# A vision transformer on one core: the order of five engines within a step of attention, and who starts the transfer of the maxima

## What was changed

Every engine's list of calls within a step of the attention phases is put in another order, and the DMA of the maxima is started by ScalarE, right behind its copy into `mT`, instead of by SyncE. No computation is added or taken away.

```diff
         @block.sync
-            def maxima(i, g):
-                if i is not None:
-                    sp.wait_ge(mt_done, image(i, g) + 1)
-                    sp.dma_start(QT[i % RING][SK:SK + MROWS, :, g * TOK:(g + 1) * TOK], mT[:, g]).then_inc(mrows_in[g], 16)
                 next_tile(0)
                 residuals(v)
+                keep(tile_at(s, 0))
+                next_tile(1)
                 stack(i, 0, HI)
-                maxima(o, 1)
-                keep(tile_at(s, 0))
+                stack(i, 0, MID)
                 stack(i, 1, HI)
-                next_tile(1)
-                stack(i, 0, MID)
-                store(v, 0)
                 keep(tile_at(s, 1))
-                stack(i, 1, MID)
                 stack(i, 0, LO)
                 next_tile(2)
+                stack(i, 1, MID)
+                store(v, 0)
+                stack(i, 1, LO)
                 next_tile(3)
-                stack(i, 1, LO)
-                maxima(m, 0)
                 keep(tile_at(s, 2))
         @block.gpsimd
                 third_part(i, 0)
                 deviation(tile_at(s, 1))
+                maxima(m, 0)
                 third_part(i, 1)
                 gather_ahead(2)
-                maxima(m, 0)
         @block.scalar
             def maxima(i, g):
...
                     nc.scalar.copy(mT[:, g, 0:T1], m_bank[:, P:TOK]).then_inc(mt_done, 1)
+                    act.wait_ge(mt_done, n + 1)
+                    nc.scalar.dma_start(QT[i % RING][SK:SK + MROWS, :, g * TOK:(g + 1) * TOK], mT[:, g]).then_inc(mrows_in[g], 16)
...
+                first_part_of_tile(tile_at(s, 2))
+                exponentials(o, 14)
                 normalized(o, 0)
                 value(i, 1)
-                exponentials(o, 14)
-                first_part_of_tile(tile_at(s, 2))
                 exponentials(o, 15)
         @block.vector
+                maximum(m, 0)
                 rotate(i, 0)
-                maximum(m, 0)
+                maximum(m, 1)
                 rotate(i, 1)
...
                 residual(v, 1)
-                maximum(m, 13)
+                second_part_of_tile(tile_at(s, 2))
                 maximum(m, 14)
                 statistics(tile_at(s, 3))
                 maximum(m, 15)
-                second_part_of_tile(tile_at(s, 2))
         @block.tensor
+                both(0)
                 project_qk(i, 0)
-                both(0)
+                both(1)
                 project_qk(i, 1)
-                both(1)
+                both(2)
                 embedding(tile_at(s, 0))
-                both(2)
+                both(3)
                 project_qk(i, 2)
-                both(3)
+                both(4)
+                transpose_maxima(o, 1)
                 project_qk(i, 3)
-                transpose_maxima(o, 1)
-                both(4)
+                both(5)
                 weigh_values(v, 1)
-                both(5)
-                transpose_tile(tile_at(s, 0), i)
-                transpose_outputs(v, 1)
                 both(6)
                 embedding(tile_at(s, 1))
                 both(7)
+                transpose_outputs(v, 1)
+                transpose_tile(tile_at(s, 0), i)
+                both(8)
                 project_output(v, 0)
+                both(9)
                 transpose_normalized(v, 1)
-                both(8)
                 project_v(i, 0)
-                both(9)
-                weigh_values(o, 0)
                 both(10)
                 embedding(tile_at(s, 2))
+                weigh_values(o, 0)
                 transpose_tile(tile_at(s, 1), i)
                 both(11)
                 transpose_maxima(m, 0)
+                both(12)
                 transpose_outputs(o, 0)
-                both(12)
+                both(13)
                 project_output(v, 1)
-                both(13)
+                transpose_tile(tile_at(s, 2), i)
+                both(14)
                 transpose_normalized(o, 0)
                 project_v(i, 1)
-                both(14)
+                both(15)
                 embedding(tile_at(s, 3))
-                both(15)
-                transpose_tile(tile_at(s, 2), i)
                 transpose_tile(tile_at(s, 3), i)
```

More of the change, by code:

```diff
@@ L415, in _ @@
                 maxima(o, 1)
+                gather_ahead(0)
                 rotated(i, 0)
-                gather_ahead(0)
                 deviation(tile_at(s, 0))
+                gather_ahead(1)
                 rotated(i, 1)
-                gather_ahead(1)
                 third_part(i, 0)
                 deviation(tile_at(s, 1))
+                maxima(m, 0)
                 third_part(i, 1)
                 gather_ahead(2)
-                maxima(m, 0)
                 deviation(tile_at(s, 2))
@@ L512, in _ @@
                 i, m, o, v = (pair(s, stage) for stage in (PR, M, O, Y))
+                exponentials(o, 0)
                 first_part_of(i, 0)
-                exponentials(o, 0)
+                exponentials(o, 1)
                 first_part_of(i, 1)
-                exponentials(o, 1)
                 exponentials(o, 2)
+                exponentials(o, 3)
                 first_part_of(i, 2)
+                maxima(o, 1)
                 first_part(i, 0)
-                exponentials(o, 3)
+                exponentials(o, 4)
                 first_part_of(i, 3)
-                maxima(o, 1)
-                exponentials(o, 4)
                 exponentials(o, 5)
                 outputs(v, 1)
+                second_part(i, 0)
+                exponentials(o, 6)
+                exponentials(o, 7)
+                first_part(i, 1)
                 first_part_of_tile(tile_at(s, 0))
[L527 to L531, removed]
                 exponentials(o, 8)
                 second_part(i, 1)
+                exponentials(o, 9)
+                normalized(v, 1)
                 value(i, 0)
-                exponentials(o, 9)
                 exponentials(o, 10)
@@ L659, in _ @@
                 i, m, o, v = (pair(s, stage) for stage in (PR, M, O, Y))
+                maximum(m, 0)
                 rotate(i, 0)
-                maximum(m, 0)
+                maximum(m, 1)
                 rotate(i, 1)
+                maximum(m, 2)
                 statistics(tile_at(s, 0))
-                maximum(m, 1)
-                maximum(m, 2)
+                maximum(m, 3)
                 rotate(i, 2)
+                maximum(m, 4)
+                rotate(i, 3)
                 normalize(tile_at(s, 0))
-                maximum(m, 3)
-                rotate(i, 3)
+                maximum(m, 5)
                 without_first(i, 0)
-                maximum(m, 4)
-                maximum(m, 5)
-                second_part_of_tile(tile_at(s, 0))
                 maximum(m, 6)
@@ L676, in _ @@
                 divide(v, 1)
+                maximum(m, 7)
                 without_first(i, 1)
-                maximum(m, 7)
+                second_part_of_tile(tile_at(s, 0))
+                maximum(m, 8)
                 residual(v, 0)
-                maximum(m, 8)
                 normalize(tile_at(s, 1))
@@ L684, in _ @@
                 statistics(tile_at(s, 2))
+                maximum(m, 11)
                 second_part_of_tile(tile_at(s, 1))
-                maximum(m, 11)
                 normalize(tile_at(s, 2))
@@ L689, in _ @@
                 divide(o, 0)
+                maximum(m, 13)
                 residual(v, 1)
-                maximum(m, 13)
+                second_part_of_tile(tile_at(s, 2))
                 maximum(m, 14)
```

## The program it belongs to

```python
h = tok(x, W, b); h = concat([cls_tok, h], axis=1)
h = h + attn0(layernorm(h))      # rotary q and k, causal softmax, output projection
h = h + experts(layernorm(h))    # 4 experts, the best one for each token, gelu
h = h + attn1(layernorm(h))      # the same attention without the rotation
h = h + ffn(layernorm(h))        # w0, new_gelu, w1
```

## Where the time went without the edit

| | before |
|---|---|
| median of 3 runs | 3668.33 us |
| the profiled execution | 3664.86 us (span 3663.0 us) |
| TensorE busy, weight loads | 2995.6 us (82%), 2620.4 us |
| VectorE, ScalarE, GpSimd busy | 1906.8, 1329.6, 962.1 us |
| 100 to 1300 us (a0): TensorE busy, granted clock | 973.83 of 1200 us, 0.91 |
| 2250 to 3250 us (a1): TensorE busy, granted clock | 816.95 of 1000 us, 0.94 |
| DMA share and rate, a0 and a1 | 0.58 and 103 GB/s, 0.51 and 100 GB/s |

### Its profile

The page is one execution under the profiler, slowest core; times in us unless marked ns, Lnnn a source line. Parts: engine busy times, 40 slices in busy tenths (PEclk is TensorE's granted clock), DMA queues, the critical chain, the costliest instruction groups (busy, mean ns, idle before and its releaser), DMA issues. The chain is left out here.

```text
span 3663.0 us, 73550 instructions
## 1 busy us (share of the span) xinstructions
PE 2995.6 (82%) x27030; PEld 2620.4 (72%) x27030; DVE 1906.8 (52%) x4983; ACT 1329.6 (36%) x2996; POOL 962.1 (26%) x1645
## 2 busy tenths in 40 slices
PE   4688888878887886849999748887888888859999
PEld 3576676766676765749999726666766666659999
DVE  3555565555565654743333246555565665544443
ACT  1333333333333332123333214444444444423333
POOL 3322232322322223740000133333333333100000
PEclk8899999998999996559999859998999999979999
DMA  3555555665555634321121145555555555311111
GB/s 106 93 102 111 102 106 99 105 111 99 98 108 101 109 66 145 112 80 56 58 60 53 53 76 100 102 103 101 101 103 103 107 107 104 69 54 53 45 52 39
DMA packets 378801, 325.18 MB, mean 89 GB/s; under 512 B 51203, under 2 KB 360867, under 8 KB 378499
## 3 DMA queue, kind: packets, MB, share of 16 engines
q1 hardware_dynamic: 369026, 301.78, 40.8%
q0 software_dynamic: 9472, 19.38, 1.9%
HBM read 131.36 MB, written 71.66 MB: 55 GB/s over the span
## 5 line engine op out<-in xcount | busy, mean ns | idle before, releaser
L633 DVE TENSOR_REDUCE a_mx<-a_ps_b 128x2 f32<-128x394 f32 (+1 forms) x1024 | 573.1, 566 | 520.4 <-PE a_ps_b L719 516.7
L445 ACT ACTIVATE a_probs<-a_ps_c 128x394 f32<-128x394 f32 (+1 forms) x1024 | 515.2, 504 | 798.6 <-PE a_ps_c L719 795.4
L714 PE MATMUL a_ps_c<-a_QT,a_KT 99*128 99x197 bf16 (+1 forms) x3072 | 374.0, 232 | 151.3 <-DMA a_QT<-a_mT 150.9
L759 PE MATMUL a_ps_work<-a_xs,a_wqk 128*96 128x394 f32 x1280 | 343.2, 406 | 156.5 <-DVE a_xs L598 95.0
L714 PE MATMUL a_ps_b<-a_KT,a_QT 96*128 96x197 bf16 (+1 forms) x3072 | 370.5, 231 | 24.5 <-DMA a_KT<-a_parts 19.3
L759 PEld LDWEIGHTS a_ps_work<-a_xs,a_wqk 128*96 128x96 f32 x1280 | 222.5, 189 | 226.5 <-DVE a_xs L598 110.5
L714 PEld LDWEIGHTS a_ps_c<-a_QT,a_KT 99*128 99x128 bf16 (+1 forms) x3072 | 209.4, 109 | 242.7 <-DMA a_QT<-a_mT 167.3
L387 POOL TENSOR_TENSOR a_parts<-a_rest,a_parts 96x788 bf16<-96x788 f32 x128 | 205.7, 1607 | 441.1 <-ACT a_parts L469 441.1
L719 PE MATMUL a_ps_b<-a_mask_q,a_ident_b 128*128 128x256 bf16 (+1 forms) x1024 | 311.4, 304 | 0.0
L719 PE MATMUL a_ps_c<-a_mask_k,a_ident_b 128*128 128x256 bf16 (+1 forms) x1024 | 311.0, 304 | 0.0
L714 PEld LDWEIGHTS a_ps_b<-a_KT,a_QT 96*128 96x128 bf16 (+1 forms) x3072 | 250.2, 110 | 65.8 <-DMA a_KT<-a_parts 20.2
(11 more groups left out here) (182 smaller groups left out, 5396.7 us busy)
## 6 DMA issues: line engine op xcount, KB each, us to landing
a_QT<-a_parts SPq DMA_DIRECT2D x768, 73.9 KB
a_KT<-a_parts SPq DMA_DIRECT2D x768, 73.9 KB
a_patches<-in_patches SPq DMA_DIRECT2D x99, 480.0 KB, 8.6
h_attn<-a_y SPq DMA_DIRECT2D x128, 96.0 KB
e_x<-sorted_x SPq DMA_DIRECT2D x37, 288.0 KB, 2.7
sorted_y<-e_y SPq DMA_DIRECT2D x37, 288.0 KB
f_h<-h_attn SPq DMA_DIRECT2D x33, 288.0 KB, 3.0
h_embed<-a_h SPq DMA_DIRECT2D x98, 96.0 KB, 7.1
```

What stands on the lines that cost most here:

```text
L445: nc.scalar.activation(dst[:, heads[0]:heads[0] + n], ps_c[k % 2][0:size, 0:n * width].rearrange("p (h q) -> p h q", h=n), ACT.Exp, scale= ...
L633: nc.vector.tensor_reduce(mx[0:size, g, t, heads[0]:heads[0] + n], ps_b[k % 2][0:size, 0:n * width].rearrange("p (h q) -> p h q", h=n), AX ...
L714: mm(bank[0:l1 - l0, n * width:(n + 1) * width], left[0:depth, hd, at + l0:at + l1], right[0:depth, hd, at + r0:at + r1], start=(n == 0), ...
L759: last = mm(ps_work[0:KC, 0:G], wqk[:, ws, c * KC:(c + 1) * KC].bitcast(F32R), xs[:, x, at:at + G].bitcast(F32R), start=(n == 0), stop=(n ...
```

## A guess before measuring

TensorE, nearly always working in both attention phases, was taken as the bound, with waits mostly at a step's start. Gains of 85 + 45 + 27 less 30 made 127 us, so about 3541 us, between 3440 and 3660 us.

## On the chip

New time over old: 1.0328, so slower.

The changed kernel takes 3786.93 us (median of 4 runs, 3784.22 to 3788.75) where the kernel before, run beside it, took 3666.31 us: a ratio of 1.0328, with a 95% interval of 1.031 to 1.0346, or 121 us more. The profiled execution took 3788.75 us, its span is 3786.9 us.

A forecast was written before the change was run, and what follows sets the result against it.

The forecast's parts named there:

- The split of the last tile: TensorE at a step's start in both attention phases: third tile's transpose moved earlier removes nearly all of 85 us of waiting.
- A third of the waits for the maxima: TensorE's waits for maxima to land in QT, 113.0 us in a0 and 20.5 in a1: a third, 45 us, is won.
- Fewer gaps: Slow projections after TensorE's waits: half of 0.86 us comes back in each of 64 steps, 27 us won.
- Some 30 us for new waits: Both attention phases: 30 us given back for new waits, since chains between engines are only shifted.
- The way to the other side: Step openings in a0: last stack lands no earlier, projection falls behind the wait; 64 us lost, about 3732 us; slower: 0.15.

## Looking back

### Why the prediction was wrong

The prediction gave 3541 us, faster, and named the mechanism of the loss only as its rival. The measured time is 3786.93 us against 3666.31 us before.

- *The split of the last tile is ready when the next step begins, 85 us won.* Right as a mechanism: in 100 to 1300 us that wait fell from 43.6 to 0.9 us. But a wait that is removed is worth its time only if nothing else ends at the same place. Here the landing of the stacks did: before the change the scores that open a step began only 0.95 us (a0) and 2.0 us (a1) after the last stack had landed. With the rest of a step as it was, all waits ahead of them together could thus give some 32 x 0.95 + 32 x 2.0 = 94 us, an estimate from these means, and not the 130 us that the prediction counted for two of them.
- *A third of the waits for the maxima, 45 us, is won.* Wrong. After the change TensorE waited 80.8 us in a0 and 50.8 us in a1 for the maxima, in stretches of 1200 and 1000 us, together 131.6 us where it was 133.5 us before, and besides 119.1 and 121.0 us for the last stack of k. With the transfer alone moved to ScalarE in the kernel before, the wait for the maxima in a0 fell from 113.0 to 22.0 us and 64.6 us came up behind it as a wait for the last stack.
- *Fewer gaps give 27 us by the clock.* The sign was wrong, since the gaps grew. The granted clock fell from 0.94 to 0.88 in a1 and from 0.91 to 0.89 in a0, and the four projections of q and k in a step took 5.7 and 5.8 us (a0, a1) where they took 5.4 and 5.2 us, some 30 us more in 64 steps.
- *Some 30 us for new waits, since chains between engines are only shifted.* This is the step that failed. The chain is a loop: the first scores of a step need the last stack of the step before; behind them now came the first projection, then ScalarE's casts into bf16 parts, then the 24 stacks (the DMAs that put these parts into QT and KT), and the last of these is what the next step opens with. What is added to a loop is paid in every step: the steps grew by 36 us in a0 and 86 us in a1, and the gains ahead of the loop did not come at all.
- *The way to the other side: the last stack lands no earlier, the projection falls behind the wait, and a0 loses 64 us.* The mechanism was right, the place and size were not: a step of a0 grew by 1.1 us and one of a1 by 2.7 us, 36 and 86 us in 32 steps each. The waits of a1 looked small, but its step had only those 2.0 us of slack.

The main cause of the 121 us is the new order at the opening of a step on TensorE, ScalarE and VectorE (scores ahead of projections), together with SyncE's new list, and most of it lies in a1. There a step took 33.1 us before and 35.8 us after; with SyncE's old list put back alone 33.6 us (the kernel 1.0218 times the time before, where the change took 1.0328), and with the openings put back as well, up to the sixth of a step's 16 score groups, 32.6 us. In a0 a step took 41.6 us before and 42.7 us after, and 40.0 us with the openings put back and SyncE's list new except that the first stack goes ahead of keep, the write of a finished tile to memory. That the landing of the stacks closes the loop is seen where, in a1, they got a whole step more to land and no order was put back: TensorE's wait for the last stack was gone, and a step took 33.6 us, although ScalarE's first cast then waited for the same landing, as the parts of q and k have one buffer.

What these lists did is seen in the two terms of a step. From the first scores to the next pair's first stack it took 2.9 us in a1 and now takes 8.0 us, in a0 7.1 and now 11.9 us; from that first stack to the scores that need the last one it got shorter, by 2.3 and 3.6 us, which is not enough. In a1 scores ahead of projections on TensorE alone, put into the kernel before, lengthen the first term by 2.6 us (that kernel took 1.0167 times the time before), and SyncE, which now waits for keep of the first tile before it sends the first stack, by 2.4 us (seen with its list alone put back). In a0 keep was not what the first stack waited for. The transfer begun on ScalarE is no part of the loss: alone it gave 0.9953 (0.9919 to 0.9987).

The parts do not add up one by one. With TensorE's order alone put back the kernel was slower still, 1.0407; its timeline shows VectorE going on with the scores first and ScalarE's cast waiting for the last stack. And which order suits SyncE depends on the phase: with the openings put back, its old list gave 43.1 us a step in a0 and 32.6 us in a1, its new one (first stack ahead of keep) 40.0 and 36.5 us. With openings and SyncE's old list both put back and all else left changed, the kernel took 1.0013 times the time before (0.9991 to 1.0035), but not because every step was as before: in a0 ScalarE's new order behind the opening made the high part of k (the first of its three bf16 parts) 10.0 us after the first stack where it was 7.4 us, SyncE's old list waited for it, and a1 and the stretch between the phases gave the loss back. Each phase with the list that suits it was not run; by these steps it would take 32 x 3.1 = 99 us less than that kernel's 3678.21 us, an estimate. What the orders of ScalarE, VectorE and GpSimd cost by themselves was not run either.

### What to carry to other kernels

In a software pipeline look for the loop that a transfer closes from one step to the next, and write down its terms from the timeline, before the waits are summed: a short wait in front of it may be all the slack it has. How long the work stood ready after the landing, before the change, bounds what removing other waits can give. Work that does not need the transfer goes ahead of the work that does, on every engine that takes part, and an in-order queue must not wait for something young ahead of a transfer that is old. When a wait is removed, ask what lands next: here a wait for the stacks lay under the wait for the maxima.

### What the runs showed of the hardware

The stacks go out faster than they land. SyncE issues one in some 0.71 us, and in both phases of all kernels run the last of a pair's 24 landed, in the median step, 5.4 to 10.5 us after its issue had ended. In a stretch of a0 of the changed kernel in which only stacks moved (444 packets of 788 bytes, a row of a stack each), the DMA share was 0.57, at 64 GB/s (windows: stretch, length, busy time of five engines, granted clock, DMA share, GB/s):

```profile
648.00:653.50 5.50, 5.50 (x54) 5.16 (x52) 4.09 (x11) 3.67 (x7) 3.46 (x5) 1.00 0.57 64
```

At that rate 24 stacks of 73.9 KB take an estimated 28 us (24 x 73.9 x 1024 B / 64 GB/s), near the 30.8 us from the first stack to the scores that need the last one in that phase; so most of that way may be the transfers themselves, which no run with smaller transfers tested. The Trainium skill, DMA: Bandwidth & Descriptors, "Why a DMA increments its semaphore by 16 and not by 1", says that a DMA started by SyncE or ScalarE runs on the largest number of engines up to 16 that divides the slowest dimension of both its access patterns. A stack reads 96 partitions and writes 8 partitions x 12 x 394, which by that rule is 8 of the 16 engines. The trace agrees: it has 9 updates of a stacks' semaphore for each stack (2160 for 240 in a0), which fits 8 engines and one update more, against 16 for each load of patches into 128 partitions (400 for 25). The share of 0.57 agrees roughly. No run gave the stacks another shape.

A stall was paid twice here: after a wait of 4.25 us a projection that takes 1.13 us elsewhere took 1.99 us, at a granted clock of 0.50 (1.2 of 2.4 GHz) from 2702 to 2706 us in that step of a1.
